# Embedding bags by one-hot products: six count bursts a slot instead of seven

## The diff under test

The 13 groups of a slot are dealt to six steps: five of two groups (10 pairs) and a last one of three (14 pairs); before there were six of two groups and one of a single group (4 pairs). The table rows are dealt to the steps by the groups, in bursts of 15, 15, 15, 15, 15 and 23 rows, and no longer by the seven pieces in which the table is loaded and split; a burst can cross from one piece to the next. Two of the four one-hot buffers hold 14 pairs instead of 10. The places of the third split, of the second one and of the index split in VectorE's list move, and a set of gathered rows is added every 2.3 slots instead of every 2.2, which leaves three additions (before: one) for after the last slot's steps.

```diff
-    CHUNK = 2 * GROUP
     GROUPS = [(q, min(GROUP, PAIRS - q)) for q in range(0, PAIRS, GROUP)]
-    CHUNKS = [(q, min(CHUNK, PAIRS - q)) for q in range(0, PAIRS, CHUNK)]
-    NC, NG = len(CHUNKS), len(GROUPS)
+    NG = len(GROUPS)
+    CUTS = [*range(0, NG - 2, 2), NG]
+    CHUNKS = [(GROUPS[a][0], sum(m for _, m in GROUPS[a:b])) for a, b in zip(CUTS, CUTS[1:])]
+    CHUNK_OF = [c for c in range(len(CHUNKS)) for _ in range(CUTS[c], CUTS[c + 1])]
+    BURST = [g * ROWS // NG for g in CUTS]
+    NC = len(CHUNKS)
     GT, CT = NSLOT * NG, NSLOT * NC
     NBUF = 4
+    SIZE = [max(CHUNKS[n % NC][1] for n in range(i, NSLOT * NC, NBUF)) for i in range(NBUF)]
...
-    SPLIT_AT = {(1, 1): 0, (2, 2): 1, (3, 4): 2, (3, 5): 3, (0, 0): 4, (0, 1): 5, (0, 3): 6}
+    SPLIT_AT = {(1, 1): 0, (2, 1): 1, (3, 3): 2, (3, 5): 3, (0, 0): 4, (0, 1): 5, (0, 3): 6}
     JOIN_AT = (0, 2)
-    INDEX_AT = (1, 5)
+    INDEX_AT = (1, 4)
...
-    SUM_SLOT = [n * 11 // 5 + 2 for n in range(NSUM)]
+    SUM_SLOT = [n * 23 // 10 + 2 for n in range(NSUM)]
...
-            def accumulate(t, k, c):
+            def accumulate(t, k, b):
                 cnt = counts[k % 2][:, :].rearrange("p (l b) -> p l b", b=SLOT)
-                part = parts_of(t * NC + c)
-                if k == 0:
-                    pe.wait_ge(table_split, t * NC + c + 1)
-                if c == 0:
+                if b == 0:
                     if k == 0 and t >= 2:
                         pe.wait_ge(joined, t - 1)
                     pe.wait_ge(counts_ready, t * GT + (k + 1) * NG)
-                for l in range(PIECE[c], PIECE[c + 1]):
+                for l in range(BURST[b], BURST[b + 1]):
+                    c = sum(l >= x for x in PIECE[1:])
+                    part = parts_of(t * NP + c)
+                    if k == 0 and l in (PIECE[c], BURST[b]):
+                        pe.wait_ge(table_split, t * NP + c + 1)
...
-                        for g in range(2 * c, min(2 * c + 2, NG)):
+                        for g in range(CUTS[c], CUTS[c + 1]):
```

More of the change, by code:

```diff
@@ L50, in embedding_bag_mlp_program @@
     PIECE = [0, 14, 28, 41, LAST, 70, 86, ROWS]
-    PARTS = [[(0, P)] if PIECE[c + 1] <= LAST else [(0, P - 16), (P - 16, P - 1)] for c in range(NC)]
+    PARTS = [[(0, P)] if PIECE[c + 1] <= LAST else [(0, P - 16), (P - 16, P - 1)] for c in range(len(PIECE) - 1)]
+    NP = len(PARTS)
     WIDE = max(b - a for a, b in zip(PIECE, PIECE[1:])) * E
@@ L67, in embedding_bag_mlp_program @@
     NGB = 3
-    SUM_SLOT = [n * 11 // 5 + 2 for n in range(NSUM)]
+    SUM_SLOT = [n * 23 // 10 + 2 for n in range(NSUM)]
     MAGIC = 1.5 * 2.0 ** 23
-    assert BAG % GJ == 0 and BAG <= HALF and ROWS % 2 == 0 and len(PIECE) == NC + 1
+    assert BAG % GJ == 0 and BAG <= HALF and ROWS % 2 == 0
     assert NSLOT * NC % NBUF == 0 and G % 2 == 0 and T % 2 == 0
@@ L98, in embedding_bag_mlp_program, with oh_part @@
         w_d2 = sb("weight_d2", [P, DD // P * E], fp32)[:, :].rearrange("p (k n) -> p k n", n=E)
[L99 to L103, removed]
+        oh = sb("onehots", [P, sum(SIZE) * (P + ROWS)], bf16)
+        def oh_part(i, w, skip):
+            at = (sum(SIZE) * P if skip else 0) + sum(SIZE[:i]) * w
+            return oh[:, at:at + SIZE[i] * w].rearrange("p (m w) -> p m w", w=w)
+        oh_hi = [oh_part(i, P, False) for i in range(NBUF)]
+        oh_lo = [oh_part(i, ROWS, True) for i in range(NBUF)]
         idx = sb("index", [P, B // 2], i32)
@@ L134, in embedding_bag_mlp_program @@
         feat = [stage[:, :] if k == LATE else late[:, x * B:(x + 1) * B] for k in range(KF) for x in (k - (k > LATE),)]
-        FREE_RAW = T * NC % RAW
-        KA = (RAW - NC) * WIDE // HID
+        FREE_RAW = T * NP % RAW
+        KA = (RAW - NP) * WIDE // HID
         KB = KF - KA
@@ L141, in embedding_bag_mlp_program @@
         h_o = early[:, 0:KH * B].rearrange("p (k n) -> p k n", k=KH)
-        assert FREE_RAW + RAW - NC <= RAW and KB * HID <= NGB * GN * E
+        assert FREE_RAW + RAW - NP <= RAW and KB * HID <= NGB * GN * E
         assert 2 * (KF - 1) * B <= SLOT * ROWS and H_AT + KH * B <= SLOT * ROWS // 2
@@ L181, in groups_before @@
         def groups_before(s, c):
-            return s * NG + min(2 * c, NG)
+            return s * NG + CUTS[c]
         def loads_until(n):
-            return sum(2 * 16 * len(PARTS[x % NC]) for x in range(n % RAW, n + 1, RAW))
+            return sum(2 * 16 * len(PARTS[x % NP]) for x in range(n % RAW, n + 1, RAW))
         def adds_until(n):
@@ L191, in wait_used @@
         def wait_used(engine, n):
-            t, c = divmod(n, NC)
-            if c < NC - 1:
-                engine.wait_ge(piece_used, t * (NC - 1) + c + 1)
+            t, c = divmod(n, NP)
+            if c < NP - 1:
+                engine.wait_ge(piece_used, t * (NP - 1) + c + 1)
             else:
@@ L230, in _ @@
                     sp.dma_start(dst, src).then_inc(dense_loaded, 16)
-            for c in range(NC):
+            for c in range(NP):
                 if c == TAIL:
@@ L241, in _ @@
                     sp.dma_start(spill[t // 2 - 1, :, :], stage[:, :]).then_inc(spilled, 16)
-                for c in range(NC if t < T - 1 else 0):
-                    load_piece((t + 1) * NC + c)
+                for c in range(NP if t < T - 1 else 0):
+                    load_piece((t + 1) * NP + c)
                 if t < T - 2:
@@ L266, in _ @@
             for n in range(RAW):
-                c = n % NC
+                c = n % NP
                 w = 0 if c >= TAIL else (PIECE[c + 1] - PIECE[c]) * E
@@ L367, in table @@
                         if (k, p) in SPLIT_AT and (k == 0 or not last):
-                            split_piece((t if k == 0 else t + 1) * NC + SPLIT_AT[k, p])
+                            split_piece((t if k == 0 else t + 1) * NP + SPLIT_AT[k, p])
                         if (k, p) == JOIN_AT and t >= 1:
@@ L448, in count_group @@
                 q0, m = GROUPS[g]
-                c = g // 2
+                c = CHUNK_OF[g]
                 ch = k * NC + c
@@ L480, in accumulate @@
                                                 start=(n < 2), stop=(n >= 3 * ROWS - 2))
[L481 to L484, removed]
+                    if l == ROWS - 1:
+                        last.then_inc(slot_done, 1)
+                    elif k == NSLOT - 1 and l == PIECE[c + 1] - 1:
+                        last.then_inc(piece_used, 1)
             def transpose_gathered(x):
```

## The program it belongs to

```python
# dense (512, 512), sparse (26, 512, 50) indices below 12500, emb_tables (26, 12500, 64), all fp32
dense_x = relu(relu(dense @ d_w1.T + d_b1) @ d_w2.T + d_b2)                 # (512, 64)
pooled = vmap(lambda tbl, idx: take(tbl, idx, axis=0).sum(axis=1))(emb_tables, sparse)   # (26, 512, 64)
features = concatenate([dense_x, transpose(pooled, (1, 0, 2)).reshape(512, -1)], axis=1)
logits = relu(relu(features @ o_w1.T + o_b1) @ o_w2.T + o_b2)               # (512, 1)
```

## The kernel as it stood

| what | value |
|---|---|
| time, median of 3 runs | 1303.5 us (1302.12 to 1303.95) |
| the profiled execution | 1302.02 us, span 1299.9 us |
| PE busy | 1221.3 us (94%) |
| DVE busy | 1184.8 us (91%) |
| ACT busy | 1065.6 us (82%), of it 1144 copies of counts at 982 ns |
| POOL busy | 950.5 us (73%), of it 800 gathers |
| mean granted clock of TensorE | 0.993 |
| spilled sums loaded back | one load of 2560 KB, 13.4 us to landing |

### Profiler output for the unedited kernel

One profiled execution on the slowest core, in us unless ns is written; L12 is line 12 of the kernel. 1 busy time (PEld: TensorE's weight loads), 2 busy tenths in 40 slices (PEclk: granted clock), 3 DMA queues, 4 the chain that ended last, 5 costly groups with the idle time before them and its releaser, 6 DMA issues.

```text
span 1299.9 us, 80337 instructions
## 1 busy us (share of the span) xinstructions
PE 1221.3 (94%) x37304; PEld 1055.7 (81%) x37304; DVE 1184.8 (91%) x1674; ACT 1065.6 (82%) x1177; POOL 950.5 (73%) x817
## 2 busy tenths in 40 slices
PE   7899999999999999999899999999999999999998
PEld 3788888888888888888788888888888898888843
DVE  5999999999999999999999999999999999999600
ACT  4788898988889888898888989889889898988601
POOL 7876778788777777887776777788777877788200
PEclk9999999999999999999999999999999999999999
DMA  7232433323234242433424333243342433323410
GB/s 210 52 108 56 109 76 93 101 76 101 74 104 108 62 110 54 113 95 75 108 53 112 88 80 97 75 109 83 85 109 60 110 77 92 102 76 83 160 39 1
DMA packets 83207, 116.14 MB, mean 89 GB/s; under 512 B 22527, under 2 KB 53459, under 8 KB 82876
## 3 DMA queue, kind: packets, MB, share of 16 engines
q1 hardware_dynamic: 57276, 84.74, 21.9%
q0 software_dynamic: 25600, 26.27, 10.4%
HBM read 108.30 MB, written 2.62 MB: 85 GB/s over the span
## 4 chain that ended last, share of the span: by engine, by line
PE 58%; DVE 33%; issue 8%; DMA 1%; ACT 1%; SPq 0%; DVEq 0%
PE ps_pooled L478 37%; DVE onehots L310 20%; PE ps_counts L459 16%; DVE table_rest L325 7%; PE ps_counts L496 4%; DVE table_last_part L327 2%; DVE gathered_added L342 2%; PE ps_pooled L496 2%; DVE pooled_stage L356 1%; DMA counts<-d_w1T 1%; ACT counts L407 0%; DVE gathered_pooled L347 0%; DVE lo_twice L295 0%; DVE hi_twice L292 0%; DVE quotient L289 0%
## 5 line engine op out<-in xcount | busy, mean ns | idle before, releaser
L407 ACT ACTIVATE counts<-ps_counts 128x980 bf16<-128x980 f32 (+1 forms) x1144 | 1044.9, 982 | 154.9 <-PE ps_counts L459 138.2
L279 POOL DMA_INDIRECT gathered_rows<-tables,gather_row x800 | 945.0, 1181 | 261.0 <-issue 242.7
L478 PE MATMUL ps_pooled<-counts,table_rest 128*64 128x128 bf16 x8624 | 843.1, 222 | 6.0 <-issue 5.7
L478 PE MATMUL ps_pooled<-counts,table_raw 128*64 128x128 bf16 x8624 | 822.4, 222 | 18.5 <-DVE table_last_part L327 14.0
L478 PE MATMUL ps_pooled<-counts,table_last_part 128*64 128x128 bf16 x8624 | 807.2, 220 | 5.5 <-issue 5.0
L478 PEld LDWEIGHTS ps_pooled<-counts,table_raw 128*64 128x64 bf16 x8624 | 716.7, 110 | 72.8 <-DVE table_last_part L327 17.0
L478 PEld LDWEIGHTS ps_pooled<-counts,table_rest 128*64 128x64 bf16 x8624 | 737.1, 110 | 8.5 <-issue 7.9
L478 PEld LDWEIGHTS ps_pooled<-counts,table_last_part 128*64 128x64 bf16 x8624 | 733.3, 111 | 6.9 <-issue 6.4
L310 DVE TENSOR_TENSOR onehots<-hi_twice,ramp 128x1280 bf16<-128x1280 bf16 (+1 forms) x616 | 468.5, 761 | 29.3 <-PE ps_counts L459 28.7
L459 PE MATMUL ps_counts<-onehots 50*128 50x98 bf16 x11264 | 367.5, 205 | 43.8 <-DVE onehots L310 36.0
L310 DVE TENSOR_TENSOR onehots<-lo_twice,ramp 128x980 bf16<-128x980 bf16 (+1 forms) x616 | 380.2, 617 | 0.0
(11 more groups left out here) (31 smaller groups left out, 115.8 us busy)
## 6 DMA issues: line engine op xcount, KB each, us to landing
table_raw<-tables SPq DMA_DIRECT2D x220, 224.0 KB
gathered_rows<-tables,gather_row POOLq DMA_INDIRECT x800
table_raw<-tables SPq DMA_DIRECT2D x44, 192.0 KB
table_raw<-tables SPq DMA_DIRECT2D x44, 168.0 KB
index<-bag_index SPq DMA_DIRECT2D x22, 128.0 KB
table_raw<-tables SPq DMA_DIRECT2D x88, 30.0 KB
pooled_spill<-pooled_stage SPq DMA_DIRECT2D x10, 256.0 KB
counts<-pooled_spill SPq DMA_DIRECT2D x1, 2560.0 KB, 13.4
```

The lines of the kernel that those rows point to most:

```text
L279: nc.gpsimd.indirect_dma_start(g_buf[n % NGB][:, s, j, :], None, tables.rearrange("t v e -> (t v) e"), bass.IndirectOffsetOnAxis(g_row[:, ...
L407: nc.scalar.activation(out, src, ACT.Copy).then_inc(counts_ready, 1)
L478: last = nc.tensor.matmul(ps_acc[t % 2][h:h + HALF, k * SLOT:(k + 1) * SLOT], part[x][:, w:w + E], cnt[:, l, :], start=(n < 2), stop=(n >= ...
```

## Timing with the edit

New time over old: 1.0234, so slower.

The changed kernel takes 1331.77 us (median; 1330.99 to 1341.19), beside 1302.81 us for the kernel before on the same chip: ratio 1.0234, 95% interval 1.0202 to 1.0265. It is 29 us slower, where 12 us less were forecast.

The account below looks back on a forecast made before the run. VectorE was taken to set the stream's pace, TensorE having about 1 us of slack a slot. From 1303.5 us, minus 12, 3 and 1, plus 3.5 given back at the end, it forecast 1291 us, range 1282 to 1300.

Parts of the forecast that it names:

- 12 for VectorE's steps: While tables stream: one pair of one-hot instructions fewer a slot saves 0.14 us, times 88 slots 12 us.
- 3 for two additions that leave it: Two additions of gathered rows, 1.48 us each, leave VectorE's work in the stream, saving another 3 us.
- 1 for TensorE's switches: TensorE's switches between counts and table rows: perhaps 0.25 us a slot saved, showing only in the last table, 1 us.
- A step of 14 pairs: VectorE's one-hots: 0.118 us a pair and 0.14 us fixed give 1.79 us, where 10 and 4 took 1.93.
- GpSimd taken as slack: Stream: VectorE was said to set the pace, TensorE having about 1 us slack a slot; GpSimd got no term.
- given back at the end, 2 to 5 us: After the steps: three sets' additions, later last gather, weights' load beside the spilled sums' load; 3.5 us in the sum.
- The 12.6 us a slot that the prediction gave ScalarE: ScalarE's 13 copies a slot were said to need 12.6 us, below the pace.
- TensorE starved at row 86 and by PSUM: Tables' first slots: TensorE waits 1.18 us for the last split; with PSUM waits, 22 tables add 26 us; slower 0.09.

## Review

### Why the prediction was wrong

**The main cause.** GpSimd's gathers set the end. In the changed kernel the last of them ended at 1246.6 us instead of 1212.9, the three final loads waited in one queue behind the last addition, and TensorE stood idle from 1228 to 1268 us. The later addition of gathered rows alone, every 2.3 slots instead of 2.2, put into the old kernel, made it 1338.7 us against 1301.5: more than the whole change (1331.8 against 1302.8). With both that schedule and the 14-pair one-hot instructions taken back, and the six bursts kept, the kernel took 1299.3 us against 1300.5.

**Right in size, not shown in cause: the stream of tables.** The prediction's terms for the stream add up to 16 us: 12 for VectorE's steps (0.14 us a slot), 3 for two additions that leave it, 1 for TensorE's switches. The last table-row matmul started 13.7 us earlier, at 1227.5 us, and VectorE was busy 10.6 us less. A step of 14 pairs did take 1.78 us from start to start (656.27 to 658.05), where 1.79 was forecast. But the 13.7 us are not shown to come from that. At the last table's join, four slots ahead, VectorE was 9.7 us ahead (1186.7 against 1196.4 us); 4.4 us of this stood already at the first join (96.3 against 100.7). The other 4.0 us are of the end, where the old kernel's last slot stood in stalls of 2.61, 1.11 and 0.80 us beside its final loads. With the one-hots written by instructions of 10 and 4 pairs again and the old schedule, the join came 10.8 us ahead, at 1185.6 us; with the 14-pair instructions and that schedule 7.9 us ahead. One execution each, and two with the same code in the stream differed there by 6.6 us, so the 12 us are neither shown nor refuted, the near size may be luck, and what made the first table faster stays open. The 1 us of TensorE's switches doesn't show: in the last table a slot took 13.00 us (1192.01 to 1205.01), where the old kernel had 12.80.

**The step that failed: GpSimd taken as slack.** The sum had no term for it, and the price "given back at the end, 2 to 5 us" was mis-sized: the stretch from the last table row to the end of the span grew by 43.5 us, from 58.7 (1241.2 to 1299.9) to 102.2 us (1227.5 to 1329.7), 2.9 us of it for the lower clock after the idle stretch. The profile gave GpSimd 73%, but with 945.0 us of gathers, 0.3 us ahead of each (242.7 us) and 17.2 us of waits it was occupied without a break from 8.0 to 1212.9 us. Its 800 gathers ended about 4 us before they would have held up the final loads, so 2.3 slots a set could only help if GpSimd had more room than that to be held back. This also bounds what a faster stream could bring: with six bursts and nothing else of the change the last table row started 10.6 us earlier, yet the final products only 6.5 us, as the spilled sums, loaded behind the last addition, landed at 1234.8 us against 1240.2, and 3.8 us of these went again at the lower clock (0.63 from 1235 to 1245 us). The 12.6 us a slot that the prediction gave ScalarE are 12.8 by the 982 ns of the table (13 copies); this changes nothing.

**How the schedule does it.** GpSimd fills three buffers in turn, one with each set of 20 gathers, and the first set of each gathered table's ten is added together with its second. Two sets later GpSimd must wait for that addition, which moved from slots 26, 48 and 70 to 27, 50 and 73. In the old kernel with the new schedule it waited 60.4 us instead of 17.2, with gathers unchanged at 1177 ns.

**The second cause, hidden behind the first.** More than nine in ten of the gathers that started under a VectorE instruction ended 0.82 us after it. With 14-pair instructions (1.09 us instead of 0.82 and 0.42) the mean gather was 1218 ns instead of 1181, 29.6 us over 800. With the schedule put back and the long instructions kept the kernel took 1312.6 us, and with the instructions cut to 10 and 4 pairs as well 1299.3 us. With the late schedule, cutting them changed little (1334.2 us), as the gathers' 22.0 us turned into 24.0 us of waits. With the six bursts kept, all four cases were run, as ratios to the kernel before: neither 0.999, the instructions alone 1.008, the schedule alone 1.025, both 1.023. So the costs do not add: 37 us for the schedule in the old kernel and 11 to 13 us for the instructions, yet 29 us for both together. The trace of the changed kernel alone points to the wrong one: its gathers are 29.6 us longer and its waits for additions only 4.6 us (21.8 against 17.2), though it is the late addition that holds the end.

The Trainium skill bears on this in "SBUF — State Buffer", section "Who interferes with whom": a VectorE instruction with two SBUF inputs contends with a GpSimd instruction that reads SBUF. These gathers read their row numbers from SBUF and all of the one-hot instructions have two inputs there, and the trace agrees that they wait. The same section has `tensor_tensor` not stalling a DMA in a probe of its own; here gathers issued under TENSOR_TENSOR instructions did end late, by the 0.82 us, and the measurement decides for them. The section "A bandwidth-pool intuition that's wrong (but worth ruling out)" there has a blocked transfer held until about 115 ns after the VectorE instruction's end, and calls it a stall and not a sharing of bandwidth. That it is a wait for the end is what the trace shows too; when a held gather goes on it doesn't show, only that it ends 0.82 us after the instruction, where one alone takes 0.94.

**The rival that was named, TensorE starved at row 86 and by PSUM, did not come.** From 300 to 1200 us TensorE waited 10.5 us for the split of table pieces, before 11.1, and 3.6 us for one-hots, before 19.6; its waits with no releaser in the profile grew from 12.2 to 24.7 us, and the stream was faster all the same. The forecast of faster with 0.86 stood on the stream alone, and its price for slower (1317 us) on another path than the one that came.

### What to carry to other kernels

An engine's share of busy time is no measure of its slack: add the gap ahead of each of its instructions and its waits, and look when its last one ends beside the end of the stream. Before the additions into a ring of buffers are spaced out, follow each buffer back to the wait that frees it; here one shift of 0.1 slot a set became 3 slots at the set that mattered. And a load that waits for the slowest path should stand last in its queue: moving it behind the other two took the changed kernel from a ratio of 1.0234 to 1.0144, and cut the way from the last addition to the final products from 18.8 to 7.5 us.

### What the runs showed of the hardware

A gather issued under a VectorE instruction of two SBUF inputs, bf16 or fp32, ended 0.82 us after that instruction's end, in more than nine of ten cases; beside an idle VectorE it took 0.94 us. VectorE's TENSOR_REDUCE, with one SBUF input and 2.4 us long, is the opposite case: the twelve gathers that started under one, in the kernels before and after, took 0.94 to 0.95 us, and half of them ended within it (in the changed kernel one from 345.95 to 346.89 us, under the reduction from 344.87 to 347.28). A second input is not the whole of it, as gathers under the TENSOR_SCALAR of the index split, which has one input, ended 0.81 to 0.82 us after it too (seven in the changed kernel). So for the one-hots the length of VectorE's instructions, and not its busy share, set most of the cost of a gather: GpSimd lost 29.6 us while VectorE worked 10.6 us less.

After its last table rows TensorE had no matmul, and from 1230 us on the granted clock showed 0.50, the lower of its two levels; once products had begun at 1268.4 us it was 0.79 on the mean from 1270 to 1280 us and 1.00 after. The stretch from the first of these products to the end took 2.9 us longer than before.

In the kernel before, the last slot's matmuls stood still for 2.61, 1.11 and 0.80 us with no releaser in the profile, while the final loads moved 385 to 394 GB/s; with the bursts alone changed, and loads issued at 1215 us, such stalls took 3.00 and 2.45 us. What held TensorE there wasn't tried.
